# Adding the bias rows of an adaLN block on VectorE and GpSimd instead of TensorE

## The diff under test

The bias matmuls are gone. VectorE adds the q/k row, held on all partitions, as it reads the projection from PSUM into a new tile `zq`; ScalarE takes both relu parts from `zq`. GpSimd adds the gated bo row to x after the first normalisation has read x (`pre_add`), and the gated b2 row after the second (`post_add`). All rows go through one DRAM tensor and come back by broadcasting DMAs; the row of batch 0 is made by one selecting matmul. The staging buffer of the weights is now the fourth slot of the x ring. The order of the placed blocks in a window is changed on all four engines.

```diff
 # VectorE
-            def positive_part(H, t, b, g):
-                dve.wait_ge(relu_s, TPG * H + t + 1)
...
-                dve.tensor_scalar(q_ring[:, b % 2, g * TPG + t, :], Q[t % 2][:, 0:D], 0.0, None,
-                                  ALU.max).then_inc(qpos_s, 1)
-                dve.tensor_scalar(kf[:, t, :], Q[t % 2][:, D:QK], 0.0, None, ALU.max).then_inc(kpos_s, 1)
+            def add_qk_row(H, t, b):
+                dve.wait_ge(qk_mm, TPG * H + t + 1)
...
+                if t % 2 == 0 and not (H == 0):
+                    dve.wait_ge(q_s, 2 * H - 1 + t // 2)
+                    dve.wait_ge(k_s, 2 * H - 1 + t // 2)
+                dve.tensor_tensor(zq[:, t, :], Q[t % 2][:, :], qk_b[:, b % 2, :], ALU.add).then_inc(zq_s, 1)
 # ScalarE
             def negative_part(H, t):
-                act.wait_ge(qk_mm, TPG * H + t + 1)
-                if t % 2 == 0 and not (H == 0):
-                    act.wait_ge(q_s, 2 * H - 1 + t // 2)
-                    act.wait_ge(k_s, 2 * H - 1 + t // 2)
-                act.activation(er[:, t, :], Q[t % 2][:, :], ACT.Relu, scale=-1.0).then_inc(relu_s, 1)
+                act.wait_ge(zq_s, TPG * H + t + 1)
+                act.activation(er[:, t, :], zq[:, t, :], ACT.Relu, scale=-1.0)
+                act.activation(zq[:, t, :], zq[:, t, :], ACT.Relu).then_inc(relu_s, 1)
+            act.wait_ge(row0_mm, 1)
+            act.activation(qk_b[:, 0, :], Y[0][:, :], ACT.Copy).then_inc(row0_s, 1)
 # GpSimd
+            def add_row(s, row, b, g):
+                for pair in range(2):
+                    place = xr[:, b % XR, g * TPG + 2 * pair:g * TPG + 2 * pair + 2, :]
+                    gp.tensor_tensor(place, place, row[:, :].unsqueeze(1).broadcast_to([P, 2, D]),
+                                     ALU.add).then_inc(s, 1)
+            def pre_add(H, b, g):
+                gp.wait_ge(xn_a_s, TPG * H + TPG)
+                gp.wait_ge(go_in, 16 * b + 16)
+                add_row(pre_s, go_b, b, g)
+            def post_add(J, b, g):
+                gp.wait_ge(xn_b_s, TPG * J + TPG)
+                gp.wait_ge(gz_in, 16 * b + 16)
+                add_row(post_s, gz_b, b, g)
 # the window of GpSimd
-                    if f == 3 + late and do_b:
-                        rstd_b(J)
-                    if f == 1 and do_kv:
-                        add_exp_k(H - 1)
...
+                    if f == 1 and do_a:
+                        pre_add(H, b + LEAD, g)
+                    if f == 7 and do_b:
+                        post_add(J, bj, gj)
+                    if f == 3 + late and do_b:
+                        rstd_b(J)
+                    if f == 1 and do_kv:
+                        feature_k(H - 1)
 # TensorE
             def project(H, t, ...):
-                    pe.wait_ge(qk_rows_in, 16 * b)
-                    last = pe.matmul(Q[t % 2][:, :], ones_r[:, :], qk_rows[:, b % 2, :], start=False, stop=True)
             def attention_out(J, pair, b, banks=(Q[0], V)):
-                pe.matmul(o[:, :], ones_r[:, :], o_rows[:, :], start=True, stop=False)
             def ffn_down(c, G, f):
                 if f == 0:
                     if G:
                         pe.wait_ge(z_s, 2 * G)
-                    for p in range(2):
-                        pe.matmul(Y[p][:, :], ones_r[:, :], b2_rows[:, :], start=True, stop=False)
+            pe.matmul(Y[0][:, :], sel[:, :], full8[:, 0:QK], start=True, stop=True).then_inc(row0_mm, 1)
 # the window of TensorE, some of its moves
+                    if f == 3 and do_a:
+                        transpose_a(H)
                     ffn_up(c, G, g, f)
-                    if f == 6 and do_a:
-                        project(H, 2, bh)
-                    if f == 3 and do_a:
-                        transpose_a(H)
+                    if f == 7 and do_a:
+                        project(H, 2)
```

More of the change, by code:

```diff
@@ L144, in adaln_block @@
         xn_rows = xn_b[0:BATCH, :, :].rearrange("p t d -> p (t d)")
-        bias8, bo8 = xn_rows[:, 0:QKV], xn_rows[:, QKV:QKV + D]
+        bias8 = xn_rows[:, 0:QKV]
+        post8 = qp[0:BATCH, 0:2, :].rearrange("p t d -> p (t d)")
         full8 = zv[0:BATCH, :, :].rearrange("p t d -> p (t d)")[:, 0:3 * D]
[L147 to L151, removed]
+        g8, neg8, mag8 = wk[0:BATCH, 0, :], wk[0:BATCH, 1, :], wk[0:BATCH, 2, :]
+        gates8 = qT[0:BATCH, :, :].rearrange("p k n -> p (k n)")
         c8, th_rows = nt[0:BATCH, 1, 0:D], nt[0:4 * FC, 1, D:D + P]
-        b2h = qk_rows[0:2, 1, :]
+        stage = xr[:, XR - 1, :, :].rearrange("p t d -> p (t d)")
         stage_qkv = stage[:, 0:DC * QKV].rearrange("p (k n) -> p k n", k=DC)
@@ L164, in sem @@
             return ctx.enter_context(nc.semaphore(name))
-        ld_c, ld_wm, ld_qkv, ld_rows, ld_th, ld_wo, ld_w1, ld_w2, ld_b2 = (
-            sem(n) for n in ("ld_c", "ld_wm", "ld_qkv", "ld_rows", "ld_th", "ld_wo", "ld_w1", "ld_w2", "ld_b2"))
+        ld_c, ld_wm, ld_qkv, ld_rows, ld_th, ld_wo, ld_w1, ld_w2 = (
+            sem(n) for n in ("ld_c", "ld_wm", "ld_qkv", "ld_rows", "ld_th", "ld_wo", "ld_w1", "ld_w2"))
         rows_out = sem("rows_out")
@@ L172, in adaln_block @@
             sem(n) for n in ("turned", "ce_s", "silu_s", "mod_mm", "modT_s", "trig_s"))
-        bias_mm, b1_mm, rows_s, b2hi_s, b2_s = (sem(n) for n in ("bias_mm", "b1_mm", "rows_s", "b2hi_s", "b2_s"))
-        zero_s = sem("zero_s")
+        bias_mm, b1_mm, rows_s, row0_mm, row0_s = (
+            sem(n) for n in ("bias_mm", "b1_mm", "rows_s", "row0_mm", "row0_s"))
         fixed_s, wqkv_hi_s, wqkv_lo_s, w1_hi_s, w1_lo_s, w2_hi_s, w2_lo_s = (
@@ L178, in adaln_block @@
         x_in, x_out0, x_out1 = sem("x_in"), sem("x_out0"), sem("x_out1")
-        qk_rows_in, o_rows_in, prep_rows_in, gb_in = (
-            sem(n) for n in ("qk_rows_in", "o_rows_in", "prep_rows_in", "gb_in"))
+        qk_rows_in, go_in, gz_in, prep_rows_in, gb_in = (
+            sem(n) for n in ("qk_rows_in", "go_in", "gz_in", "prep_rows_in", "gb_in"))
+        pre_s, post_s = sem("pre_s"), sem("post_s")
         cst_s = sem("cst_s")
@@ L185, in adaln_block @@
         tr_a, hT_hi_s, hT_lo_s = sem("tr_a"), sem("hT_hi_s"), sem("hT_lo_s")
-        qk_mm, v_mm, relu_s, qpos_s, kpos_s, exp_s, q_s, k_s, v_s, kv_mm = (
-            sem(n) for n in ("qk_mm", "v_mm", "relu_s", "qpos_s", "kpos_s", "exp_s", "q_s", "k_s", "v_s", "kv_mm"))
+        qk_mm, v_mm, zq_s, relu_s, exp_s, q_s, k_s, v_s, kv_mm = (
+            sem(n) for n in ("qk_mm", "v_mm", "zq_s", "relu_s", "exp_s", "q_s", "k_s", "v_s", "kv_mm"))
         kv_rd, kv_ev, prep_tr, prep_cp, m_mm, mg_s = (
@@ L272, in _ @@
             sp.dma_start(xr[:, 1, :, :], x_v[1]).then_inc(x_in, 16)
[L273 to L279, removed]
+            sp.wait_ge(rows_out, 16)
             load_qk_rows(1)
+            sp.wait_ge(rows_s, 3)
+            sp.dma_start(full_rows[:, 3:7, :].rearrange("b r d -> b (r d)"), gates8).then_inc(rows_out, 16)
+            sp.wait_ge(rows_out, 32)
             load_prep_rows(0)
-            load_o_rows(0)
+            load_go(0)
             load_gb(0)
+            load_gz(0)
             sp.wait_ge(w1_hi_s, 1)
@@ L287, in _ @@
             sp.dma_start(stage_w2, W2.rearrange("(k p) n -> p k n", p=P)).then_inc(ld_w2, 16)
-            for b in range(2, XR):
-                sp.wait_ge(x_in, 16 * b)
-                sp.dma_start(xr[:, b, :, :], x_v[b]).then_inc(x_in, 16)
+            sp.wait_ge(x_in, 32)
+            sp.dma_start(xr[:, 2, :, :], x_v[2]).then_inc(x_in, 16)
             sp.wait_ge(qk_rows_in, 16)
+            sp.wait_ge(zq_s, 2 * TPG)
             load_qk_rows(2)
@@ L294, in _ @@
             load_prep_rows(1)
+            sp.wait_ge(pre_s, 4)
+            load_go(1)
+            sp.wait_ge(w2_hi_s, 1)
+            sp.wait_ge(w2_lo_s, 1)
+            sp.wait_ge(x_in, 48)
+            sp.dma_start(xr[:, 3, :, :], x_v[3]).then_inc(x_in, 16)
+            sp.wait_ge(pre_s, 8)
+            load_go(2)
             def batch(b, left):
@@ L299, in batch @@
                 if left >= 1:
-                    sp.wait_ge(o_mm, 2 * G + 4)
-                    load_o_rows(b + 1)
+                    sp.wait_ge(post_s, 2 * G + 4)
+                    load_gz(b + 1)
                 if left >= 2:
@@ L308, in batch @@
                     sp.wait_ge(qk_rows_in, 16 * b + 32)
-                    sp.wait_ge(qk_mm, TPG * (G + AHEAD))
+                    sp.wait_ge(zq_s, TPG * (G + AHEAD))
                     load_qk_rows(b + 3)
+                    sp.wait_ge(pre_s, 2 * G + 12)
+                    load_go(b + 3)
                 if left >= 1:
@@ L378, in add_exp_k, with feature_q @@
                     gp.wait_ge(exp_s, TPG * H + 2 * pair + 2)
-                    gp.wait_ge(kpos_s, TPG * H + 2 * pair + 2)
-                    gp.tensor_tensor(kf[:, t, :], kf[:, t, :], er[:, t, D:QK], ALU.add).then_inc(k_s, 1)
-            def add_exp_q(H, b, g):
+                    if pair == 0 and not (H == 0):
+                        gp.wait_ge(kv_mm, 2 * H)
```

(210 more changed lines are left out.)

101 lines of the change are left out of this document (34 added, 67 removed).

## The computation

```python
mod = (silu(c) @ wmod).reshape(8, 6, 1, 256)
sa, ca, ga, sb, cb, gb = ...          # ga, gb kept away from zero, by sign and max(abs, 0.25)
h = layernorm(x) * (1 + ca) + sa      # x is 8 x 1024 x 256
# linear attention, 16 heads of 16
q = elu(h @ Wq + bq) + 1
k = elu(h @ Wk + bk) + 1
v = h @ Wv + bv
kv = einsum('bhnd,bhne->bhde', k, v); k_sum = k.sum(n)
a = (q @ kv) / (q . k_sum + 1e-6)
x = x + ga * (a @ Wo + bo)
h = layernorm(x) * (1 + cb) + sb
hid = h @ W1 + b1                     # 256 -> 1024
act = relu(hid + quantum_phase * 0.1 * w_imag * sin(theta + 0.1 * hid))
x = x + gb * (act @ W2 + b2)          # 1024 -> 256
```

## Baseline

| | |
|---|---|
| time, median of 3 | 783.02 us (781.99 to 783.76) |
| profiled execution | 784.22 us, its span 782.4 us |
| busy TensorE (PE) | 717.6 us, 92% |
| busy VectorE (DVE) | 599.8 us, 77% |
| busy ScalarE (ACT) | 432.8 us, 55% |
| busy GpSimd (POOL) | 352.8 us, 45% |
| the chain that ended last | PE 52%, DVE 28%, issue 8%, ACT 5%, POOL 4%, DMA 1% |

### One profiled run, no edit

The page is one execution under the profiler, slowest core; times in us unless marked ns, Lnnn a source line. Parts: engine busy times, 40 slices in busy tenths (PEclk is TensorE's granted clock), DMA queues, the critical chain, the costliest instruction groups (busy, mean ns, idle before and its releaser), DMA issues.

```text
span 782.4 us, 11842 instructions
## 1 busy us (share of the span) xinstructions
PE 717.6 (92%) x4267; PEld 625.1 (80%) x4267; DVE 599.8 (77%) x1184; ACT 432.8 (55%) x682; POOL 352.8 (45%) x454
## 2 busy tenths in 40 slices
PE   6898888999999999999999999999989999889895
PEld 4577767888879787888888888888879788788785
DVE  4764688786887969786896968787796966978774
ACT  1333446565657566475756556475756656546463
POOL 3043424454553636345453635456444554635332
PEclk9979889999999999999999999999999999999999
DMA  5350000000020002000020001100000000000000
GB/s 191 110 185 0 15 1 1 13 29 1 8 81 15 28 1 88 1 27 15 1 89 14 28 1 44 46 15 28 0 35 15 28 1 35 1 28 1 34 28 28
DMA packets 9933, 25.60 MB, mean 33 GB/s; under 512 B 1026, under 2 KB 6222, under 8 KB 8852
## 3 DMA queue, kind: packets, MB, share of 16 engines
q1 hardware_dynamic: 9740, 24.81, 8.8%
q10 hardware_dynamic: 136, 0.05, 0.0%
HBM read 16.38 MB, written 8.48 MB: 32 GB/s over the span
## 4 chain that ended last, share of the span: by engine, by line
PE 52%; DVE 28%; issue 8%; ACT 5%; POOL 4%; DMA 1%; SPq 0%; POOLq 0%; ACTq 0%; DVEq 0%
PE U L1012 5%; PE U L1014 5%; PE U L1013 5%; DVE xn_a L765 4%; PE Y L1012 4%; DVE xn_b L848 4%; PE Y L1013 4%; PE Y L1014 4%; PE Q L1012 4%; DVE a_lo L875 3%; PE Q L1013 3%; PE Q L1014 3%; DVE wk L862 3%; DVE st_b L835 2%; ACT L501 2%
## 5 line engine op out<-in xcount | busy, mean ns | idle before, releaser
L1012 PE MATMUL Y<-w_hi,a_hi 128*128 128x256 f32 x512 | 149.5, 292 | 2.4 <-DVE a_lo L875 2.4
L1013 PE MATMUL Y<-w_lo,a_hi 128*128 128x256 f32 x512 | 144.6, 282 | 0.0
L1014 PE MATMUL Y<-w_hi,a_lo 128*128 128x256 f32 x512 | 144.6, 282 | 0.0
L405 POOL TENSOR_SCALAR wk<-wk,cst 128x512 f32<-128x512 f32 x128 | 89.5, 700 | 121.5 <-DVE wk L869 121.5
L862 DVE SCALAR_TENSOR_TENSOR wk<-U,nt 128x512 f32<-128x512 f32 x128 | 87.9, 686 | 72.7 <-ACT nt L546 72.0
L546 ACT ACTIVATE nt<-U,cst 128x512 int32<-128x512 f32 x128 | 87.9, 686 | 86.0 <-PE U L1014 84.3
L875 DVE SCALAR_TENSOR_TENSOR a_lo<-wk,a_hi 128x512 fp32r<-128x512 f32 x128 | 110.3, 862 | 29.2 <-ACT a_hi L560 29.2
L1012 PE MATMUL U<-h_hi,w_hi 128*128 128x512 f32 x256 | 110.2, 431 | 4.2 <-DVE wk L869 2.3
L552 ACT ACTIVATE wk<-wk,cst 128x512 f32<-128x512 f32 x128 | 92.3, 721 | 31.5 <-DVE wk L862 31.4
L869 DVE SCALAR_TENSOR_TENSOR wk<-wk,gcoef,U 128x512 f32<-128x512 f32 x128 | 93.9, 733 | 16.6 <-ACT wk L552 16.4
L1012 PEld LDWEIGHTS Y<-w_hi,a_hi 128*128 128x128 f32 x512 | 97.0, 189 | 7.5 <-DVE a_lo L875 3.4
(11 more groups left out here) (184 smaller groups left out, 1534.2 us busy)
## 6 DMA issues: line engine op xcount, KB each, us to landing
xr<-in_L_attn_x SPq DMA_DIRECT2D x8, 1024.0 KB, 5.7
out<-xr SPq DMA_DIRECT2D x16, 512.0 KB, 2.6
stage<-in_L_ffn_W SPq DMA_DIRECT2D x2, 1024.0 KB, 6.3
q_ring<-in_L_wmod SPq DMA_DIRECT2D x1, 1536.0 KB, 6.4
ga_b<-full_rows SPq DMA_DIRECT2D x8, 128.0 KB, 2.7
bv_b<-full_rows SPq DMA_DIRECT2D x8, 128.0 KB, 3.0
gb_b<-full_rows SPq DMA_DIRECT2D x8, 128.0 KB, 2.9
stage<-in_L_attn_Wq SPq DMA_DIRECT2D x1, 256.0 KB, 9.1
```

The lines of the kernel that those rows point to most:

```text
L405: gp.tensor_scalar(wk[:, f % 4, :], wk[:, f % 4, :], 1.0, cst[:, c // FC // GPB, FC + f:FC + f + 1], ALU.mult, ALU.add).then_inc(tb_s, 1)
L1012: pe.matmul(out, a[0], b[0], start=first, stop=False)
L1013: pe.matmul(out, a[0], b[1], start=False, stop=False)
L1014: return pe.matmul(out, a[1], b[0], start=False, stop=last)
```

## A guess before measuring

The prediction took TensorE, busy 94.3 of 100 us in mid-run, to bound the kernel. From 783 us it took 31 for matmuls, added 10 for returning waits and 2 for start-up: 764 us, range 751 to 779 in 8 cases of 10.

## Measured

New time over old: 0.925, so faster.

The changed kernel takes 723.74 us (722.5 to 724.02) against 782.5 us for the kernel before in the same comparison: a ratio of 0.925, interval 0.922 to 0.927.

What follows compares the result with a forecast made beforehand.

Steps and rivals of the forecast that it cites:

- the sum: Whole kernel: 783 us before, minus 31 for matmuls, plus 10 for waits, plus 2 for batch 0's row, giving 764 us.
- the operations moved off TensorE: Work passed to VectorE, ScalarE and GpSimd in the windows: predicted to return 10 us as TensorE waits for VectorE.
- the start-up cost of 2 us: Before the first projection can be read, the row of batch 0 passes a matmul and a copy: 2 us more.
- TensorE is nearly full, so what leaves it shortens the windows: Mid-run windows: TensorE busy 94.3 of 100 us, so removing its work shortens them if the other engines keep up.
- The matmul term: Windows and start-up groups: 136 bias matmuls of 512 columns go, at 0.23 us each, about 31 us saved.
- What was to come back as waits: In the windows, a third to a half of the 31 us returns as TensorE waits for VectorE; 10 us summed.
- The strongest counter-case named: GpSimd's additions delay its bias step and slow VectorE; VectorE and FFN chain set windows: about 795 us; slower by over 0.2%: 0.10.

## Afterwards

### Why the prediction was wrong

The direction was right, the size was not: 764 us was forecast, within 751 to 779, and 723.7 us was measured.

**The main cause of the miss is the new order of the blocks, which had no term in the sum.** The forecast read the change as operations that move between engines. The old operations in the new order took 752.4 us against 780.9: 28.5 us, half of the whole gain. With that term the same sum would have given about 736 us, still 12 us high. Against the sum's other terms, the operations moved off TensorE brought 6 us where they were to cost 10, the start-up cost of 2 us was not seen, and the matmuls brought 24 us where 31 was forecast; together these make up about 11 of the 12 us.

**The step that failed is "TensorE is nearly full, so what leaves it shortens the windows".** A busy share of 94% was taken for a limit. A large part of the time of the windows of before was set by a chain through VectorE's blocks, and TensorE was held up behind it: in a window of 44.65 us its waits for VectorE lie 15 to 29 us after the start. The new operations in the old order took 802.3 us with the 136 bias matmuls gone, 21 us slower than before, and TensorE's idle time in a pair of windows doubled, from 4.6 to 9.5 us. With GpSimd's additions cut to 8 of 256 columns as well it took 782.4 us against 778.9, still no faster. In the old order the removed matmuls earned nothing once what replaced them was paid for.

**The order very likely worked in part through collisions that the trace of before shows.** The same application of the first normalisation on VectorE (`xn_a`) takes 0.41 us alone and 1.35 us while a GpSimd addition runs; the spreading of the k sums (`ksr`) takes 0.28 and 1.06 us. The new order puts these blocks where no GpSimd addition runs: with the old operations VectorE's busy time fell from 599.8 to 568.5 us by the order alone. Moving just the statistics and the application of the first normalisation to the head of their steps gave 10 us (768.2 against 778.9, ratio 0.987). VectorE's order alone gave 20 us (761.2 against 780.9), the other engines' orders the rest of the 28.5. How much of the 20 is the collisions and how much the earlier place of blocks that TensorE waits for (`xn_b`, `zv`, the sum with x) was not separated beyond that.

**The matmul term was right in mechanism and close in size, but only in the new order.** The changed kernel with 128 all-zero matmuls put back took 745.0 us: by the ratios to the kernel before, 0.955 and 0.925, they cost about 24 us, 0.18 us each, where 0.23 us each, 31 us for 136, was forecast. With them back TensorE has no idle time in a pair of windows, so there it is the limit; without them it is nearly so, since each matmul gave back most of its 0.23 us.

**What was to come back as waits did not.** Of the 31 us, a third to a half, 10 us in the sum, was to return through GpSimd's long additions and the collisions with VectorE. That did happen in the old order, where those additions cost 18 us (ratio 1.028 in full, 1.005 at 8 columns). In the new order TensorE's idle time in a pair is 0.4 us, so in steady windows nothing of that kind is left to return. All the operations but the matmuls (the one PSUM read, the additions, the second relu) are worth 0.8% of the time together on top of the new order, 6 us in favour of the change: ratio 0.963 with the order alone, 0.955 with the new operations as well and all-zero matmuls in the places of the old. Their durations were near the forecast: VectorE's addition of the q/k row (`zq`) 672 ns for an estimated 680, GpSimd's additions of the b2 and bo rows 1.33 and 1.50 us for up to 1.46.

**The start-up cost of 2 us was not seen.** The first window begins at 106.5 us of the changed trace and at 107.7 us of the one before. The start-up also lost bias matmuls, so a small cost may be hidden in that.

The strongest counter-case named, GpSimd's additions holding up its bias step until VectorE and the FFN chain set the window, at 795 us, is close to what the old order gave: 802.3 us with the full additions. The new order kept it from happening, not the durations.

The parts by the ratios, of 783 us: the order 29 us, the operations off TensorE 6 us, the matmuls 24 us, together the 59 us measured. They hold in this sequence only, since the last two earn nothing, or less than nothing, without the first. Why the new operations in the old order are not faster than before even with the additions cut to 8 columns stays open. VectorE's collisions at `xn_a` are there as before (634 ns on average, 632 before), so they are not what is new. ScalarE has two relus a tile in front of its copy of v and its sine, TensorE has a new wait of 1.2 us a pair for that copy, and ScalarE has 19% of the chain that ended last where it had 5% before. These point to ScalarE, and to its wait for VectorE's addition of the q/k row. In this run ScalarE's relus of the third tile also stay at the head of the next window, as in the new order, which may cost something by itself. No run separated these.

### What to carry to other kernels

Before pricing what leaves the busiest engine, follow the chain of waits through one period of the loop: if the engine's waits end on another engine's blocks, removing its work can earn nothing, as with the 136 matmuls here in the old order. Compare the minimum and the mean duration of each VectorE group; where an instruction takes two or three times its least, look at what GpSimd runs at that moment, and move one of the two. When a change adds long GpSimd operations, the order of blocks is part of its price: the same operations were 21 us slower than the start in one order and 59 us faster in the other.

### What was not expected of the hardware

VectorE's small `tensor_scalar` operations from SBUF are stretched up to fourfold by a running GpSimd addition (`ksr` 0.28 to 1.06 us, `xn_a` 0.41 to 1.35 us). (`ksr` reads its tensor from SBUF and only a scalar from PSUM.) `a_lo`, with both tensors in SBUF, goes from 0.69 to 1.49 us. It works the other way as well: GpSimd's bias step took 1.13 us beside that `a_lo` and 0.69 us alone. Two operations of the same size that read one of their tensors from PSUM did not stretch: `wk<-U,nt` stayed at 686 ns on average before and 680 after, `zq` at 672 ns, and the longest of each took 0.69 us. The Trainium skill's "SBUF — State Buffer", section "SBUF: two separate sides", says that of a GpSimd operation and a VectorE operation that needs the shared pair (in a two-port mode, or with two SBUF inputs beside a GpSimd operation that reads SBUF) whichever starts first has it for its whole instruction and the other blocks fully. The durations of `xn_a`, `ksr`, `a_lo` and the bias step agree with it.
